# Lead of the token-row loads in the expert stage of an attention and mixture-of-experts kernel: four tiles in place of seven

### What does this kernel compute?

```
h   = layernorm(x)*(1+ca) + sa
x   = x + ga * attention(h)          # 16 heads of 8, three neighbouring blocks of 128 keys, a band mask
h   = layernorm(x)*(1+cb) + sb
top2, softmax of two router logits   # 8 experts
out = sum over the two chosen experts of weight * ( (silu(h @ w1[e]) * (h @ w3[e])) @ w2[e] )
x   = x + gb * out
```

### Which lines change?

A new constant XLEAD = 4 takes the place of XRING = 7 wherever SP decides how far ahead a row load is issued. The number of row buffers stays 7, and load_xs(n) still waits for the scatter of tile n-7. SP issues the rows of tiles 0 to 3 ahead of its loop, and in pass n the rows of tile n+4. The waits for the second list and the last rows stand in pass n = 9. No other engine's program is changed.

```diff
     XRING = 7
+    XLEAD = 4
...
-            for n in range(XRING):
+            for n in range(XLEAD):
                 load_xs(n)
             copy_h2(B - 2)
             for n in range(NTILE):
...
                     load_w1(n + TRING)
-                if n + XRING < NTILE:
-                    if n + XRING == NEARLY:
+                if n + XLEAD < NTILE:
+                    if n + XLEAD == NEARLY:
                         sp.wait_ge(s["list_ready"], 4)
                         sp.wait_ge(s["blanked"], 32)
                         for done, count in xs_put_by(B):
                             sp.wait_ge(done, count)
-                    load_xs(n + XRING)
+                    load_xs(n + XLEAD)
```

### Where does the old version spend its time?

One profiled execution on the slowest core, in us unless ns is written; L12 is line 12 of the kernel. 1 busy time (PEld: TensorE's weight loads), 2 busy tenths in 40 slices (PEclk: granted clock), 3 DMA queues, 4 the chain that ended last, 5 costly groups with the idle time before them and its releaser, 6 DMA issues.

```text
span 365.0 us, 7355 instructions
## 1 busy us (share of the span) xinstructions
PE 281.4 (77%) x2264; PEld 206.5 (57%) x2264; DVE 202.3 (55%) x513; ACT 185.1 (51%) x393; POOL 160.5 (44%) x252
## 2 busy tenths in 40 slices
PE   3578799999999989996739869297779687788900
PEld 2234445455555545553319869297779677787800
DVE  5668887879897899998761725011122112111227
ACT  7422667676766656666426434235454454544400
POOL 3130344457564879697873374313232232322410
PEclk9999999999999999999978996879899999999975
DMA  3922232324232437614544343234333444236056
GB/s 90 182 57 65 67 90 62 123 61 137 65 126 70 124 87 158 100 40 130 161 131 103 101 118 101 73 82 122 98 86 95 124 98 119 88 100 168 24 164 195
DMA packets 42245, 38.22 MB, mean 105 GB/s; under 512 B 5208, under 2 KB 32104, under 8 KB 42208
## 3 DMA queue, kind: packets, MB, share of 16 engines
q1 hardware_dynamic: 37872, 31.16, 33.6%
q0 software_dynamic: 2272, 4.69, 4.0%
q10 hardware_dynamic: 2064, 1.91, 1.9%
HBM read 23.58 MB, written 6.75 MB: 83 GB/s over the span
## 4 chain that ended last, share of the span: by engine, by line
PE 14%; DMA 14%; issue 10%; SPq 6%; POOL 4%; DVE 3%; ACT 1%; another core or an unknown queue 1%; POOLq 0%; ACTq 0%
DMA w_t<-in_L_ffn_experts_w_dram 7%; PE psA L1469 5%; DMA y_d<-ys,vx 4%; PE psB L1483 4%; PE psA L1473 4%; SPq L348 2%; POOL xs_d L710 2%; SPq L349 2%; DMA xs_d<-pay,dest 2%; SPq L341 1%; POOL y_d L777 1%; DMA probs<-y_d 1%; ACT ys L559 1%; DVE probs L1219 1%
## 5 line engine op out<-in xcount | busy, mean ns | idle before, releaser
L1179 DVE TENSOR_TENSOR qs<-psA,parts 128x512 f32<-128x512 f32 x39 | 27.0, 691 | 104.6 <-PE psA L1473 91.1
L919 DVE TENSOR_REDUCE negm<-psA 128x4 f32<-128x1024 f32 x64 | 77.6, 1221 | 11.4 <-PE psA L1295 10.9
L777 POOL DMA_INDIRECT y_d<-ys,vx x39 | 37.5, 963 | 104.9 <-ACT ys L559 104.0
L487 ACT ACTIVATE probs<-psB 128x512 f32<-128x512 f32 x128 | 71.2, 595 | 23.6 <-PE psB L1317 20.7
L1469 PE MATMUL psA<-qs,w_t 128*128 128x128 f32 x312 | 45.6, 292 | 30.9 <-DMA w_t<-in_L_ffn_experts_w_dram 28.1
L1469 PEld LDWEIGHTS psA<-qs,w_t 128*128 128x128 f32 x312 | 40.7, 204 | 34.0 <-issue 30.9
L649 POOL TENSOR_SCALAR_AFFINE_SELECT probs<-probs 128x512 f32<-128x512 f32 x64 | 39.8, 646 | 32.4 <-ACT probs L487 32.3
L1292 PE MATMUL psA<-kd,qs 96*128 96x512 bf16 x128 | 47.8, 397 | 1.5 <-DVE negm L919 1.5
L1317 PE MATMUL psB<-qs,kd 98*128 98x256 bf16 x256 | 45.1, 273 | 1.2 <-ACT probs L487 0.6
L1473 PE MATMUL psA<-qs,w_t 128*128 128x128 f32 x312 | 44.1, 288 | 0.0
L1483 PE MATMUL psB<-kd,qs 128*128 x312 | 43.4, 284 | 0.7 <-ACT ys L559 0.7
(11 more groups left out here) (188 smaller groups left out, 346.0 us busy)
## 6 DMA issues: line engine op xcount, KB each, us to landing
w_t<-in_L_ffn_experts_w_dram SPq DMA_DIRECT2D x39, 256.0 KB
kd<-parts SPq DMA_DIRECT2D x96, 32.0 KB
qs<-parts SPq DMA_DIRECT2D x42, 64.0 KB
mod_sb<-mod_d SPq DMA_DIRECT2D x8, 320.0 KB, 4.0
vx<-xs_d SPq DMA_DIRECT2D x39, 65.0 KB
w_sb<-in_L_ffn_experts_w_dram SPq DMA_DIRECT2D x4, 512.0 KB, 3.7
pay<-pay SPq DMA_DIRECT2D x8, 128.0 KB, 2.3
probs<-y_d SPq DMA_DIRECT2D x3, 256.0 KB, 4.6
```

The costliest lines, as they stand in the source:

```text
L487: nc.scalar.activation(probs[:, kt, n % PRING], psB[:, kt, :].rearrange("p (h q) -> p h q", h=H2), ACT.Exp).then_inc(s["exped"], 1)
L777: pool.indirect_dma_start(y_d, bass.IndirectOffsetOnAxis(ap=xs[:, n % XRING, C:C + 1].bitcast(I32), axis=0), ys[:, n % YRING], None).then_ ...
L919: nc.vector.tensor_reduce(negm[:, b % 2, :, :, j], psA[:, n % 2].rearrange("p q (h k) -> p q h k", h=H2), AX.X, ALU.max, negate=True).then ...
```

### What were the times without the change?

| what | value |
|---|---|
| median of 3 runs | 369.69 us (369.64 to 372.96) |
| the profiled execution, its own time | 366.82 us |
| its span, first to last instruction | 365.0 us |
| PE busy | 281.4 us, 77% |
| DVE, ACT, POOL busy | 202.3, 185.1, 160.5 us |
| granted TensorE clock, mean over the span | 0.948 |

### Faster or slower?

The edit saved 8.5% of the run time.

The changed kernel has a median of 336.79 us (334.47 to 338.88, 10 runs) against 369.57 us for the kernel before on the same chip (364.25 to 373.98, 10 runs). The ratio is 0.9147, with a 95% interval of 0.9098 to 0.9196: 8.5% less, or 0.0853 x 369.57 = 31.5 us. The profiled execution took 334.42 us with a span of 332.7 (366.82 and 365.0 before). PE's product g is L1470, its down product L1484.

A forecast was written before the change was run, and what follows sets the result against it. PE was taken to be held up by w1 loads queued in SP behind row loads waiting for scatters. Gains of 24.1 + 5.1 + 0.4 = 29.6 us off 369.69 gave 340.1 us, range 331 to 349.

The forecast's parts named there:

- What bounds the kernel: Expert stage: PE waits for w1 loads, 26.4 us, queued in SP behind row loads that wait for scatters.
- Steady stage: Tiles 10 to 38: PE runs at 2.79 us a tile instead of 3.73; 24.1 us gained after the clock deduction.
- slow clock: Half clock at tile 10 after PE's idle time, kept in the forecast: 2.04 us taken off the gain of 26.2.
- Second list, tile 10: w1 of tiles 10 to 12 goes out before the second list's wait; tile 10 starts at 232.8, gaining 5.1 us.
- both unexplained delays: Waits on "remote" signals ahead of tiles 7 and 10, which the trace cannot explain; forecast to stay.
- Tiles 3 to 9: PE's w1 wait at tile 4 covered by DVE's routing; the one at tile 6 gains 0.4 us, bounds 0 and 1.7.
- Start and end: First rows and transpose, and everything from the last scatter on: forecast to stay unchanged.
- Sum: 24.1 + 5.1 + 0.4 = 29.6 us off the median of 369.69, giving 340.1 us.
- SP stays too slow: Rival: SP's gaps, bunched loads or late w1 leave half the lateness; 13.2 us less gain, time 353; chance 0.12.
- rows come too late: Rival: row loads issued later become the wait in PE's loop; with 12 us landing, time 374; chance 0.02.
- the delays go as well: Rival: the "remote" waits around tiles 7 and 10 vanish too; sum 39.5 us, time 330; chance 0.12.

The follow-up runs named there:

- e3: Changed kernel with row loads four tiles ahead up to pass 8, seven ahead again from pass 9; 364.98 us, 0.981 of the kernel before.
- e5: Changed kernel with ten row buffers in their own tensor, rows seven tiles ahead, still needing the scatter of three tiles before; 343.0 us, 0.9268 of the kernel before.
- e4: Changed kernel with rows seven ahead and second-list wait in pass 6, no row loads in passes 7 to 9, then four ahead; 345.45 us, ratio 0.9302.
- e11: The changed kernel itself, unaltered, measured again; 337.96 us, 0.916 of the kernel before.
- e6: Changed kernel with XLEAD = 3, rows three tiles ahead instead of four; 337.91 us, 0.9134 of the kernel before.
- e9: Changed kernel plus unused put_rows into spare DRAM: four behind the scatter of tile 18, two behind 24, one behind 30; 346.72 us, ratio 0.9383.

### Why the prediction came out as it did

- *What bounds the kernel* was right: w1 loads behind row loads behind scatters. e3 and e5 show both links: put the long wait back and the 3.69 us a tile return; keep the early issue, take away only what it waits for, and they go.
- *Steady stage*: PE's own 2.79 us a tile was right to the third digit (2.789 over 28 tiles). The term that was mis-sized is the slow clock: I took 2.04 us off, to 24.1, because PE would still stand at tile 10. It stood one tile earlier, the clock fell at tile 9 (4.30 us, 1.5 over 2.79), and the steady stage gained the whole 26.2. Where PE does stand at tile 10, in e4, the term is right.
- *Second list, tile 10*: 5.1 us here and 0.4 at tile 6 were forecast; from tile 2 to tile 10 6.5 came, and 4.9 in e11. The SP order at tiles 10 to 13 came as described. The step that missed is that both unexplained delays stay where they were; that the sum still came near is in part luck. From g to g, tiles 6 to 9 took 6.00, 5.50, 3.05 and 10.41 us before. The prediction left the first three and made the last 5.3, 19.9 in all; 3.87, 4.08, 6.74 and 4.30 came, 19.0 in all. The wait of 2.82 us ahead of tile 7 and the slow clock behind it are gone, 3.5 us less than forecast; the other stand came one tile earlier, 3.7 us more at tile 8; tile 9 lost the stand but ran at the slow clock, 1.0 less than forecast. I had kept the delays because no instruction of the engines involved changed. That they go with POOL's runs of transfers, and shift against PE's tiles when PE comes sooner, I did not see.
- *Tiles 3 to 9*: at tile 4, PE now waits 0.94 us for DVE at 207.49 (for the routing, not yet for the hidden product), and tile 5 starts at 209.19 where it started at 209.13, so that wait was covered as worked out. From tile 2 to tile 6 it is 14.64 us where it was 15.19, 0.55 less (0.3 in e11), against the 0.4 forecast.
- *Start and end*: they were to stay. Tile 0 came 1.5 us earlier here, but in e11, the same kernel, it starts at 193.87, 2.1 later than before the change; so two executions of one kernel differ by more than that. The end took 0.4 longer here and 0.2 in e11.
- *Sum*: 29.6 us forecast, 31.5 by the ratio. In the two traces it is 32.3, 2.7 more: 2.1 of slow clock not lost at tile 10, 1.0 ahead of it, less 0.4 at the end.
- *Rivals*: that SP stays too slow falls with its 27 waits for g, so that it has time left. That rows come too late falls with e6, at an even shorter lead. That the delays go as well came true for the first of them, as far as PE is concerned; the second only moved, and tile 10 did not start near 230. They need neither a late SP nor the second list, since e9 makes such a stand without both.

### What carries over to other kernels?

A queue that issues in order passes every wait on to the loads behind it, so look at what the head of the queue waits for, not at its load: here a row load too early by two or three tiles, waiting for a buffer, made weight loads late and cost 8% with no transfer added. Choose the lead so that the buffer's last user is done when its turn comes (buffers less the tiles still in flight), and try one or two values beside it; if several give the same time, the wait is off the path. When a stand remains that the trace ascribes to no one, look for what another engine does in bursts at that moment, and make that burst at a quiet place to test it.

### What did the runs show of the hardware?

I had not expected that POOL's indirect transfers hold up PE's results. When it issued four extra ones without a gap, in a stage without any stand, PE's matmuls went on starting in their usual step, but ACT stood 3.77 us until it had a result whose matmuls were recorded as done 5.6 us before, SP stood 5.8 us for the same result, and PE then 4.06; two extra ones cost PE 1.69, one 0.2, four spread ones 1.7 once.

The Trainium skill, SBUF — State Buffer, section Who interferes with whom, gives DMA ports of its own, shared with no engine. The pace of e9's matmul starts agrees with that, yet the kernel lost 8.8 us to seven transfers, so the price lies in when the waiting engines can go on, and there the measurement decides.

Behind the stand in e9 the granted clock was 0.50, the lower level of 1.2 GHz, and that tile took 5.50 us. A stand alone does not bring that: ahead of tile 9 the changed kernel's PE stood 3.79 us, with 0.50 behind it, but in e6 it stood 3.77 us, the granted clock stayed at 1.00, and the tile took 2.89 us:

```profile
229.13 1.16 PE L1470 MATMUL psA<-qs,w_t 128*128 128x128 f32 x8 [3.77 <-ACT qs L570]
...
232.02 1.15 PE L1470 MATMUL psA<-qs,w_t 128*128 128x128 f32 x8
```

What in the chip holds the results back is open: transfers of fewer rows, to another place, or by another queue were not tried.
